# Layer 2's first transposes and reads moved into the MLP of layer 1, and the turned maxima in PSUM bank 4 in place of bank 7

## The edit

The turned maxima go to bank 4, except those of each layer's first two turns, which stay in bank 7. The wait of a turn for VectorE's reading of bank 7 goes, as does most of to_tokens' wait for the maxima; a turn waits for ScalarE's copy of bank 4, and weigh waits for the copy of the turned maxima. In the MLP of layer 1 all three transposes of group 16 run in step 5 and those of group 17 in step 7, in place of steps 5 to 7 and the end, and group 17's write and read are issued in step 7 and no longer at the start of layer 2. The order of the maxima, the by-token products and the sums of group 18 around it changes with that, on all engines.

```diff
@@ -228,6 +228,10 @@
         pairs = [ctx.enter_context(nc.psum_tensor(f"banks{2 * i}", [128, 2, 512], F32)) for i in range(4)]
         bank = [pairs[i // 2][:, i % 2, :] for i in range(8)]
 
+        def turned_max(P):
+
+            return bank[7 if P % 32 < 2 else 4][:].bitcast(BF16)[:, 0:T]
+
         qk_scr = nc.dram_tensor("qk_scr", [2, 2, 3, D, H, TG], BF16, kind="Internal").ap()
         tok_scr = nc.dram_tensor("tok_scr", [2, 2, 4, G, 3, D, H, 32], BF16, kind="Internal").ap()
         v_scr = nc.dram_tensor("v_scr", [2, 4, G, D, H, 32], F32, kind="Internal").ap()
@@ -482,9 +486,6 @@
                         load_chunk(i)
                     for i in range(1, L):
                         sp.wait_ge(q_gs[i], 16)
-                if l == 2:
-                    write_parts(l, n0 + 1)
-                    read_parts(l, n0 + 1)
                 for g in range(8):
                     if g < 6:
                         write_parts(l, n0 + g + 2)
@@ -526,9 +527,9 @@
                     if l < 3 and l != 1 and g in (4, 6):
                         write_parts(l + 1, n + (g - 4) // 2)
                         read_parts(l + 1, n + (g - 4) // 2)
-                    if l == 1 and g == 6:
-                        write_parts(l + 1, n)
-                        read_parts(l + 1, n)
+                    if l == 1 and g in (5, 7):
+                        write_parts(l + 1, n + (g - 5) // 2)
+                        read_parts(l + 1, n + (g - 5) // 2)
                     if l == 2 and g in (5, 7):
                         turn_values(n + (g - 5) // 2)
                     if l == 3:
@@ -655,7 +656,7 @@
             def turn_max(P):
                 pe.wait_ge(d_sm, CR + 2 * (P + 1))
                 pe.wait_ge(d_mt, CR + P)
-                pe.transpose(bank[7][:].bitcast(BF16)[:, 0:T], negm[:, P % G].rearrange("t s j -> t (s j)"), identb[:]) \
+                pe.transpose(turned_max(P), negm[:, P % G].rearrange("t s j -> t (s j)"), identb[:]) \
                     .then_inc(s_mt, 1)
 
             def scores(l, U):
@@ -801,8 +802,9 @@
                     for u in range(UNITS):
                         U = UNITS * n + u
                         if u % 2 == 1 and U + 3 < last:
-                            if U - 1 > 64 * l:
-                                pe.wait_ge(d_on, CR + (U - 1) // 2)
+                            pe.wait_ge(a_ot, CR + (U - 1) // 2)
+                            if g == 0 and u == 1 and l > 0:
+                                pe.wait_ge(d_gate, CR + 2 * m0)
                             turn_max((U + 3) // 2)
                         if U + AHEAD < last:
                             scores_for_max(l, U + AHEAD)
@@ -810,7 +812,7 @@
                             scores(l, U + 1)
                         if u % 2 == 0 and (g or u):
                             nb = U // 2 - 1
-                            pe.wait_ge(d_mt, CR + min(nb + 3, last // 2))
+                            pe.wait_ge(d_mt, CR + 32 * l + 2)
                             pe.wait_ge(d_on, CR + nb)
                             to_tokens(nb)
                         if l == 0 and (g, u) == (6, 6):
@@ -822,9 +824,8 @@
                             turn_weights(0, 6)
                         if u == 1:
                             pe.wait_ge(a_v, CR + 2 * n + 2)
-                            if g == 0 and l > 0:
-                                pe.wait_ge(d_gate, CR + 2 * m0)
                         if u % 2 == 1:
+                            pe.wait_ge(d_mt, CR + min((U + 3) // 2 + 1, last // 2))
                             weigh(U - 1)
                             weigh(U)
                         if u == 0 and new is not None:
@@ -1020,8 +1021,6 @@
                         return (d_gate, CR + 2 * m0 - 1), (d_gate, CR + 2 * m0)
                     if l < 3 and g in (4, 6):
                         k = M + (g - 4) // 2
-                        if l == 1 and g == 6:
-                            return (d_r1, CR + 3 * N + 3), (d_r1, CR + 3 * N + 2)
                         return (a_ht, CR + 4 * (NTH[k] + 1)), (d_hm, CR + 4 * (NTH[k] + 1))
                     if l < 3 and g in (5, 7):
                         n = N + (g - 5) // 2
@@ -1065,16 +1064,11 @@
                         values(3, N, 0, 6)
                         pe.wait_ge(a_vt, CR + 4)
                         values(3, N, 1, 7)
-                    if l == 1 and g == 6 and t == 1:
-                        pe.wait_ge(d_hm, CR + 4 * (NTH[M + 1] + 1))
-                        q_and_k(2, N, 1, 7)
-                    if l == 1 and g == 6 and t == 3:
-                        pe.wait_ge(d_r1, CR + 3 * N + 1)
-                        q_and_k(2, N, 2, 6)
-                    if l in (1, 2) and g == 7 and t == 4:
-                        if l == 2:
-                            pe.wait_ge(q_mask, 16 * 12)
-                        scores_for_max(l + 1, U0)
+                    if l == 1 and g == 7 and t >= 3:
+                        q_and_k(2, N + 1, t - 3, t - 3)
+                    if l == 2 and g == 7 and t == 4:
+                        pe.wait_ge(q_mask, 16 * 12)
+                        scores_for_max(3, U0)
                     if t == 4 and g > 0 and turned_mlp(l, g):
                         turn(turned_mlp(l, g)[0], *before(g))
 
@@ -1096,21 +1090,31 @@
                         q_and_k_by_token(n, b, o)
                     if l < 3 and g == 4 and b == 0:
                         pe.wait_ge(q_wq[l], 32)
-                    if l in (1, 2) and g == 7:
+                    if l == 2 and g == 7:
+                        if b == 1:
+                            first_turn()
+                        if b == 2:
+                            scores(3, U0)
+                        scores_for_max(3, U0 + 1 + b)
+                    if l == 1 and g == 5 and b in (0, 1, 3):
+                        m = (0, 1, 1, 2)[b]
+                        if m == 2:
+                            pe.wait_ge(d_r1, CR + 3 * N + 1)
+                        q_and_k(2, N, m, m % 2)
+                    if l == 1 and g == 7:
                         if b == 0:
-                            scores_for_max(l + 1, U0 + 1)
-                        if b == l % 2 + 1:
+                            pe.wait_ge(d_r1, CR + 3 * (N + 1) + 1)
+                            q_and_k(2, N + 1, 2, 0)
+                        if b == 1:
+                            pe.wait_ge(d_r1, CR + 3 * (N + 1) + 3)
+                            scores_for_max(2, U0)
+                        if b == 2:
+                            scores_for_max(2, U0 + 1)
+                        if b == 3:
+                            q_and_k_by_token(N + 2, 0, 6)
                             first_turn()
-                            scores_for_max(l + 1, U0 + 2)
-                        if b == l % 2 + 2:
-                            scores(l + 1, U0)
-                        if l == 2 and b >= 2:
-                            scores_for_max(l + 1, U0 + 1 + b)
-                    if l == 1 and g in (5, 7) and b == 3:
-                        pe.wait_ge(a_ht, CR + 4 * (NTH[M + (g - 3) // 2] + 1))
-                        q_and_k(2, N + (g - 5) // 2, 0, 6)
-                    if l == 1 and g == 7 and b == 3:
-                        scores_for_max(2, U0 + 3)
+                            scores_for_max(2, U0 + 2)
+                            scores(2, U0)
                     if l in (0, 2) and g in (4, 6) and b > 0:
                         n = N + (g - 4) // 2
                         if b == 1:
@@ -1168,17 +1172,14 @@
                         project(l, N - 1, 0, 6)
                         project(l, N - 1, 1, 7)
                 if l == 1:
-                    pe.wait_ge(d_mt, CR + U0 // 2 + 1)
-                    q_and_k(2, N + 1, 1, 7)
-                    pe.wait_ge(d_r1, CR + 3 * (N + 1) + 1)
-                    q_and_k(2, N + 1, 2, 6)
-                    scores_for_max(2, U0 + 4)
-                    for b in range(G):
-                        if b < 2:
-                            pe.wait_ge(d_r1, CR + 3 * (N + 1) + 2 + b)
+                    for b in range(1, G):
+                        if b == 1:
+                            pe.wait_ge(d_mt, CR + U0 // 2 + 1)
                         else:
                             pe.wait_ge(a_qt, CR + 4 * (N + 2 - 16) + b - 1)
-                        q_and_k_by_token(N + 2, b, 7 - b % 2)
+                        q_and_k_by_token(N + 2, b, 6 + b % 2)
+                        if b < 3:
+                            scores_for_max(2, U0 + 2 + b)
 
             pe.wait_ge(a_si, CR + 2)
             pe.wait_ge(q_id, 16 * 2)
@@ -1359,8 +1360,8 @@
                     if l == 2 and g == 7 and t == 4:
                         values_out(3, N, 0, 6)
                         values_out(3, N, 1, 7)
-                    if l == 1 and g == 6 and t in (2, 4):
-                        part1(N, t // 2, 7 if t == 2 else 6)
+                    if l == 1 and g == 7 and t >= 3:
+                        part1(N + 1, t - 3, t - 3)
```

(56 more changed lines are left out.)

## The computation

```python
h = modulate(rmsnorm(x, g1, D), scale_msa, shift_msa)
qkv = h @ qkv_w.T + qkv_b
qkv = qkv.reshape(B, N, 3, HEADS, HEAD_DIM).transpose(2, 0, 3, 1, 4)
q, k, v = (qkv[0], qkv[1], qkv[2])
q = rmsnorm(q, qg, HEAD_DIM)
k = rmsnorm(k, kg, HEAD_DIM)
q = q * HEAD_DIM ** (-0.5)
attn = jax.nn.softmax(jnp.einsum('bhqd,bhkd->bhqk', q, k), axis=-1)
o = jnp.einsum('bhqk,bhkd->bhqd', attn, v)
o = o.transpose(0, 2, 1, 3).reshape(B, N, D)
o = o @ proj_w.T + proj_b
x = x + gate_msa[:, None, :] * o
h2 = modulate(rmsnorm(x, g2, D), scale_mlp, shift_mlp)
m = jax.nn.gelu(h2 @ fc1_w.T + fc1_b, approximate=True) @ fc2_w.T + fc2_b
x = x + gate_mlp[:, None, :] * m
```

## The kernel as it stood

| | before |
|---|---|
| median of 3 runs (lowest to highest) | 1541.4 us (1532.85 to 1543.26) |
| profiled execution, its time and its span | 1537.86 us, span 1536.0 us |
| TensorE products busy | 1409.2 us (92%) |
| VectorE busy | 1028.2 us (67%) |
| ScalarE busy | 781.9 us (51%) |
| GpSimd busy | 569.8 us (37%) |
| granted TensorE clock, mean | 0.969 |

### One profiled run, no edit

One profiled execution on the slowest core, in us unless ns is written; L12 is line 12 of the kernel. 1 busy time (PEld: TensorE's weight loads), 2 busy tenths in 40 slices (PEclk: granted clock), 3 DMA queues, 4 the chain that ended last, 5 costly groups with the idle time before them and its releaser, 6 DMA issues.

```text
span 1536.0 us, 41073 instructions
## 1 busy us (share of the span) xinstructions
PE 1409.2 (92%) x16016; PEld 1058.1 (69%) x16016; DVE 1028.2 (67%) x2537; ACT 781.9 (51%) x1290; POOL 569.8 (37%) x771
## 2 busy tenths in 40 slices
PE   5799988999999999999998867886999999999998
PEld 2377766777777776777777656665776677767776
DVE  4688876666776667888446668887546576666342
ACT  2377764333323336776555456665545366655543
POOL 3355542211131214554324345554324344333222
PEclk9799999999999999999999889999999899999999
DMA  4665631111022123554001234444115776774011
GB/s 129 156 155 145 166 93 53 51 44 44 36 68 73 25 82 98 142 144 115 18 32 39 71 107 112 103 108 119 29 41 72 130 108 114 143 128 94 28 51 47
DMA packets 209129, 134.94 MB, mean 88 GB/s; under 512 B 142461, under 2 KB 191320, under 8 KB 202730
## 3 DMA queue, kind: packets, MB, share of 16 engines
q1 hardware_dynamic: 188978, 129.74, 35.4%
q10 hardware_dynamic: 19960, 2.57, 1.2%
HBM read 98.24 MB, written 33.24 MB: 86 GB/s over the span
## 4 chain that ended last, share of the span: by engine, by line
PE 66%; DMA 11%; DVE 9%; issue 4%; SPq 4%; POOL 3%; ACT 2%; POOLq 0%; DVEq 0%; ACTq 0%
PE banks L979 9%; PE banks L962 8%; PE banks L999 7%; DMA qk<-qk_scr 7%; PE banks L950 6%; PE banks L685 5%; DVE negm L1569 4%; PE banks L651 4%; PE banks L669 3%; SPq L448 3%; PE banks L607 3%; PE banks L716 2%; PE banks L963 2%; PE banks L673 2%; PE banks L693 2%
## 5 line engine op out<-in xcount | busy, mean ns | idle before, releaser
L1569 DVE TENSOR_REDUCE negm<-banks 128x8 bf16<-128x1024 f32 x256 | 311.1, 1215 | 90.7 <-PE banks L651 88.7
L1262 ACT ACTIVATE prob<-banks 128x1024 f32<-128x1024 f32 x256 | 262.5, 1025 | 186.6 <-PE banks L673 183.7
L2026 POOL TENSOR_TENSOR X<-X,gx 128x288 f32<-128x288 f32 x128 | 104.3, 827 | 267.8 <-DVE gx L1599 266.1
L1393 ACT ACTIVATE hid<-banks 128x512 f32<-128x512 f32 x144 | 85.9, 597 | 219.5 <-PE banks L963 219.4
L979 PEld LDWEIGHTS banks<-wfc,hid 128*128 128x128 f32 x1152 | 156.7, 190 | 31.9 <-issue 20.1
L669 PE MATMUL banks<-qk 54*128 54x128 bf16 (+1 forms) x2048 | 169.5, 236 | 5.4 <-issue 3.3
L673 PE MATMUL banks<-mT,identb 64*128 64x128 bf16 x2048 | 166.2, 225 | 0.0
L979 PE MATMUL banks<-wfc,hid 128*128 128x144 f32 x1152 | 161.6, 286 | 1.7 <-DVE hid L1769 1.7
L651 PE MATMUL banks<-qk 54*128 54x128 bf16 (+1 forms) x2048 | 123.1, 242 | 38.0 <-DMA qk<-qk_scr 18.9
L962 PE MATMUL banks<-hT,wfc 128*128 128x512 f32 x288 | 148.6, 597 | 1.0 <-DVE hid L1481 0.5
L685 PE MATMUL banks<-prob,V 128*32 128x128 f32 x4096 | 145.8, 285 | 1.5 <-issue 1.5
(11 more groups left out here) (172 smaller groups left out, 2796.3 us busy)
## 6 DMA issues: line engine op xcount, KB each, us to landing
qk<-qk_scr SPq DMA_DIRECT2D x96, 216.0 KB
gbuf<-gate_scr SPq DMA_DIRECT2D x64, 288.0 KB, 4.6
qk_scr<-parts SPq DMA_DIRECT2D x48, 288.0 KB, 2.8
qk<-qk_scr SPq DMA_DIRECT2D x96, 144.0 KB
qk<-cw_scr SPq DMA_DIRECT2D x8, 1024.0 KB, 4.9
qk_scr<-parts SPq DMA_DIRECT2D x48, 144.0 KB, 2.4
qk<-qk_scr SPq DMA_DIRECT2D x96, 72.0 KB
qk<-tok_scr SPq DMA_DIRECT2D x32, 216.0 KB
```

The source lines that it names most:

```text
L1262: act.activation(prob[:, 2 * (U % 3):2 * (U % 3) + 2, :], pairs[1][:], ACT.Exp, scale=scale).then_inc(a_exp, 1)
L1569: dve.tensor_reduce(negm[:, u // 2, :, 4 * (u % 2):4 * (u % 2) + 4], pairs[0][:].rearrange("q s (h k) -> q s h k", k=T), AX.X, ALU.max, ne ...
L2026: pool.tensor_tensor(x, x, gx[:, q, :, :], ALU.add).then_inc(g_x, 1)
```

## A guess before measuring

TensorE was taken to wait on VectorE in attention and on a read and a maximum at the layer 1 to 2 boundary. 1541.4 less 21 to 29 (bank 13 to 19, boundary 8 to 10) gave 1516 us, range 1496 to 1534.

## Timing with the edit

The kernel needs nearly the same time, 0.38% less.

The changed kernel takes 1534.0 us (median of 20 runs, 1525.29 to 1538.28), the kernel before 1538.47 us (20 runs, 1532.85 to 1546.44). The ratio is 0.9962, with a 95% interval of 0.9948 to 0.9977: about 5.8 us faster. Forecast were 25 us.

The account below looks back on a forecast made before the run.

Parts of the forecast that it names:

- the bank: Every attention stage: turned maxima in bank 4 spare the turn's wait for VectorE's reading of bank 7; gain 13 to 19 us.
- the boundary: Layer 1's MLP to layer 2: earlier parts and group 17's read remove most of 6.67 us, part of the rest; gain 8 to 10.
- The step that failed: Wait moved to the weighing, behind 0.79 us of issue; VectorE's copy 0.4 us after its reading; some 17 us hidden in 42 waits.
- A second step: Attention stages: with bank 4 the turn waits only for ScalarE's copy, for which the unit before already waited.
- The clock: Bank term named no clock effect; only the boundary's 8 to 10 us included a little clock.
- A smaller part: Attention stages: VectorE gets its next scores sooner, so part of TensorE's 12.5 us of waits for VectorE's maxima should go.
- The risk named: MLP steps 5 and 7 stall TensorE; weighing waits delay copies 0.2 us in each of 124; about 1560 us; 0.08 slower by over 1%.

## Looking back

### Why the prediction was wrong on the size

The forecast was 1516 us, 25 us less than the 1541.4 known then, as the sum of 13 to 19 us for the bank (the turned maxima in bank 4 in place of bank 7) and 8 to 10 for the boundary (the work of layer 2's first groups placed in the MLP of layer 1). Measured were 1534.0 against 1538.47 us, 5.8 us less by the ratio of 0.9962. (The turn is the transpose of a block's maxima, the weighing the product of prob and V.)

- **The boundary, 8 to 10 us: right in size, with some luck.** The reason given was that work of groups 16 and 17 made earlier, and the read of group 17 inside the MLP, would take away a wait of 6.67 us for that read and part of one of 3.08 us for a maximum. With only this half of the change the kernel took 1528.18 us, a ratio of 0.9946 or 8.3 us (interval 4.2 to 12.5). The read's wait is gone, the other is 2.15 us, and TensorE is busy 14.79 of the 20 us from 880 to 900 where it was busy 9.69. In the profiled execution, though, 13.8 us were won by the end of layer 2 and 4.3 lost again in layer 3, whose code is the same; the forecast had neither.
- **The bank, 13 to 19 us: wrong, and the whole miss.** With only this half the kernel took 1542.73 us, a ratio of 1.0022 (0.9995 to 1.0049). The changed kernel is 2.5 us slower than the one with the boundary alone by the two ratios and 5.8 by the medians; the intervals overlap, so that the bank gains nothing is shown, and how much it loses is not settled.
- **The step that failed** is the estimate that VectorE's copy of the turned maxima comes 0.4 us after its reading of the block before, so that an issue time of 0.79 us would hide 0.4 us of every wait. The trace of the kernel before contradicts it. Of its 128 copies 118 have such a reading less than 20 us ahead; none of these ends less than 0.55 us after the reading, the median is 1.21 us, and 82 are above 0.8. VectorE mostly has a reduction between the two, as here:

```profile
971.35 0.31 DVE L1587 TENSOR_TENSOR On<-banks,rec 128x144 f32<-128x144 f32 x1
971.57 1.19 DVE L1539 TENSOR_REDUCE ss<-hid 128x32 f32<-128x288 f32 x2
972.68 0.21 DVE L1576 COPY mT<-banks 128x128 bf16<-128x128 bf16 x1
```

- At the changes of group in layer 2 VectorE has the head factors and a modulation between the reading and the copy, and the copy ends 3.3 us after the reading. The new wait ahead of the weighing is 2.80 us there, five times, where the turn's wait had been 0.99. Over the whole kernel 29.5 us of waits of the turn became 8.2 us of the turn and 37.2 us ahead of the weighing.
- **A second step** missed as well, that the turn would wait only for ScalarE's copy of bank 4. It needs its own maxima too, and in most of the 42 waits their reduction ended 0.51 us before VectorE's reading of the block was over. So the freed turn could start at most about that much earlier, where the mean wait was 0.7 us.
- **The clock was put at nothing for the bank**, and it is the form in which the bank costs in layer 2. From group 17's first weighing to group 22's first TensorE is idle 24.5 us in the changed kernel and 25.6 in the one with the boundary alone, but the same products take 121.7 and 114.4 us, at a granted clock of 0.91 and 0.98. Each of the five waits of 2.80 us has a stretch at 1.2 GHz that begins near its end.
- **A smaller part came true:** TensorE's waits for VectorE's maxima, 12.5 us before, are 8.5 us in the changed kernel and 8.1 with the bank alone. It did not reach the time.
- **The main cause of the small gain** is therefore this: in bank 7 the copy of the turned maxima had slack, as only the next unit's turn to tokens and scores of later units needed it; in bank 4 the weighing of the same unit overwrites the bank, so it must wait for that copy, and through it for all that VectorE's program has ahead of it. These waits eat what the turn gained, and the long ones are followed by slower products. With that wait taken out (the copy reading another place) and all else kept, the kernel took 1516.6 us, 17.4 us less by the medians and 14.9 by the two ratios. With the copy only moved ahead of the head factors and the modulation in layer 2, it took 1523.77 us, 6.6 us less than the changed kernel by the ratios, and the mean granted clock went from 0.963 to 0.971 in the profiled execution.
- **The risk named** had two parts. The MLP steps that took up the work did not lose what the boundary won. The delay ahead of the weighing did come: 37.2 us in 47 waits, the longest 2.80, where the estimate was 0.2 us in each of 124, which is 24.8 us. (Added to 1541.4 this gives 1566 us and not the 1560 named.)

The Trainium skill, in PSUM — Partial Sum Buffer, section Terms, says that TensorE writing and ScalarE or VectorE reading the same bank and quadrant at once is an error. By that rule the users of tiles that share a bank need an order in either bank, and here the move handed the wait to another pair of operations. No run here shows such a collision.

### What to carry to other kernels

When a buffer is moved to spare a wait, write down for each user of the old and the new place who now waits for whom, and look in the program of the engine waited for at everything that stands ahead of the releasing instruction: that queue, not the instruction's own 0.2 us, is the price. The trace of the kernel before already holds that distance, so it can be read there and need not be estimated. A short copy on which the busiest engine depends belongs ahead of work that nobody awaits. Look at the granted clock beside the waits: here the 2.80 us waits cost more in the products behind them than in idle time. Test a change with two halves one half at a time; here one half won 8.3 us and the other won nothing.

### What had not been expected

A line of waits did not give its worth in either direction. With the 37.2 us ahead of the weighing taken out, TensorE's idle time fell by 6.2 us only, as the waits for VectorE's maxima grew by 16.5; but its products took 14.2 us less, at a mean granted clock of 0.971 in place of 0.963. With the copy moved ahead in layer 2, TensorE was idle 4.1 us longer over the whole profiled execution (119.7 to 123.8) and its products took 12.6 us less (1413.9 to 1401.3).

The wait of 2.80 us was put down to "issue" and not to VectorE's copy, though the weighing started 0.1 us after that copy ended. Such a line is read with the timeline of the other engines beside it.

Layer 3's attention took 200.3 us in the profiled execution before and 204.6 us in that of the kernel with only the work moved into the MLP of layer 1, whose layer 3 is the same code, from its first weighing to that of its last group. The granted clock from 1240 to 1400 us was 0.98 and 0.95 (sixth number after the stretch's length):

```profile
1240.00:1400.00 160.00, 156.04 (x2155) 117.17 (x2157) 102.95 (x211) 93.69 (x140) 67.08 (x88) 0.98 0.72 125
```

```profile
1240.00:1400.00 160.00, 154.69 (x2149) 115.74 (x2144) 102.06 (x205) 92.89 (x138) 61.48 (x80) 0.95 0.71 123
```

This takes back 4.3 of the 13.8 us that this kernel had won by the end of layer 2. The other traces point the same way: the three kernels that enter layer 3's attention by 1213 us take 203.2 to 204.6 us for it, the three that enter it from 1222 us on take 200.3 to 201.6. That is one execution each, and why it is so stays open.
